# A language-model tower on one core: output projection and routing joined in one stage, ternary rows and weight splitting moved to other stages

## Chip, cores, metric

One Trainium2 chip, one core of it. The metric is the device time of one execution of the whole program in microseconds, the median of several runs.

## What is computed

Token ids of 4 sequences of 512 tokens go through two layers of width 256. Cut to what matters here:

```python
scale = 1.0 / max(mean(abs(table)), EPS)                      # the whole 32000 x 256 table
h = (clip(round(table * scale), -1, 1) / scale)[x]            # ternary rows of the tokens
h = h + attn0(layernorm(h))       # q, k, v = x @ Wq + bq, ...; causal softmax; y = o @ Wo + bo;
                                  # (y - mean(y)) * rsqrt(var(y) + EPS) * gamma + beta
h = h + ffn0(layernorm(h))        # gate: softmax(x @ gate_w.T + gate_b), the best 2 of 8 experts per token,
                                  # expert: relu(x @ w1[e] + b1[e]) @ w2[e] + b2[e], weighted and summed
h = h + attn1(layernorm(h))       # one Wqkv, relative position bias, softmax, out @ Wout + bout
h = h + ffn1(layernorm(h))        # three layers with weights of +1 and -1
```

## The kernel before

The program is a row of stages: embedding, projection to q, k and v, attention, output projection, routing, experts, then projection, attention and output projection of the second layer, and the layer with signs. A `Stage` (L62) owns its semaphores and buffers. When it opens, POOL releases each of its semaphores with one instruction (`begin`, L78 to L82) and all engines meet in a barrier; when its block ends, they meet again, after each engine has drained. Inside a stage each engine has its own list of instructions, written out by hand, with waits on semaphores; so what stands behind a waiting instruction on the same engine waits too. All plain transfers are issued by SP (one queue), the indirect ones by POOL (another queue). P is 128, TPS = 4 tiles of 128 tokens make a sequence, DC = 2 chunks of 128 make the width of 256.

**Embedding** (`embed_stage`, L109). SP loads the ids, then streams the table in 16 pieces of 2 MB through a ring of four slots; ACT sums the absolute values of slots 0 and 2, DVE those of 1 and 3. POOL gathers the 2048 token rows into `resid`. At the end of its list SP loads the projection's weights (`weights.load`, L168): three blocks, four columns of biases, one bias row on all partitions. When the mean is known (L222 to L234), ACT scales the rows of a sequence (L206), DVE makes -1, 0 and 1 of them in two instructions (L238, L243), and ACT multiplies by the step into `resid` (L210), for four sequences.

**Projection** (`qkv_stage`, L376), used twice. The weights are split into a rounded part `w_hi` (ACT, five instructions, L493 to L495) and a remainder `w_lo` (DVE, five, L545 to L555), the biases are scaled (L497). In the second layer DVE and ACT first add the two weighted expert rows of each token (`combine`, L571, `gate_second`, L501). Each sequence is normalised (`Norm`, L254: statistics on DVE, inverse deviation on POOL, rows on DVE), turned on PE (`Turn`, L299), split again, and multiplied. The products are split in three parts (L519 to L567), which SP stores to scratch memory (L639) for the attention stage.

**Output projection** (`rows_out_stage`, L1188), used twice. PE turns the attention's rows (L1244), ACT copies them out of PSUM (L1272), PE multiplies by the weights (L1254). With two pairs of banks for turned rows PE turns a sequence ahead. In the first layer DVE then adds the bias (L1281), takes statistics (L1289 to L1294), POOL makes the inverse deviation (L1228, L1231), and DVE scales by gamma and adds to `resid` (L1300, L1306). SP issues the loads of the experts' second weights (`prefetch`, 8 MB and more).

**Routing** (`route_stage`, L1359). `resid` is normalised again, with statistics and rows on DVE; SP stores the rows to `x_rows` (L1426); PE turns them (L1468), ACT copies them (L1511), PE makes the logits (L1479). Then a long chain of small DVE instructions (L1538 to L1620) picks two experts per token and gives each token a place in one of 39 tiles of 128 rows that belong to one expert each. At its end SP loads the first weights of the first two tiles (L1350) and POOL gathers their rows (`feed.gather`, L1354, called at L1452).

**Experts** (`experts_stage`, L1623). A loop over the 39 tiles: PE turns the gathered rows (L1696), makes the hidden layer (L1708) and the output (L1719); ACT applies the bias and relu (L1756), DVE copies (L1776, L1783), POOL gathers and scatters rows, SP loads first weights. SP also loads the weights of the second projection after the third tile's (L1658), and at the end the experts' rows (`mixture.load`, L1332).

The order of work around the change is thus set by hand on each engine, by SP's one queue, and by the barriers between the stages.

## Time and profile before

| what | value |
|---|---|
| time, median of 3 runs (lowest, highest) | 1297.64 us (1297.38, 1299.66) |
| the profiled execution's own time, its span | 1299.36 us, 1297.6 us |
| mean granted TensorE clock | 0.926 |
| busy: PE, PE's weight loads, DVE, ACT, POOL | 1008.1, 746.4, 681.8, 589.6, 218.8 us |
| DMA: moved, mean rate | 160.74 MB, 124 GB/s |

The span is the time from the first to the last instruction of the profiled execution, which is one of several runs. Busy times are those of the whole span; the stages have different limits, so what a change in one stage is worth is read from that stage. A timeline row gives the start, the time it took (several instructions of a kind are merged, xN), the engine, the line in the code, the operation, what it writes and reads, and in brackets how long the engine stood idle before it and what ended that. POOLq and SPq are the queues of instructions of POOL and SP, in which DMA issues, drains and semaphore instructions stand.

### The profile page before, as it was taken

The numbers are of one execution on the slowest core, as the hardware profiler recorded it, in microseconds if no ns is written. First come the engines' busy times: TensorE is split into PE (matmuls) and PEld (weight loads), VectorE is DVE, ScalarE is ACT, GpSimd is POOL, SyncE is SP. The second block draws the span as 40 slices with busy tenths as digits, with TensorE's granted clock in tenths as the row PEclk, the third lists the DMA queues.
The fourth block names the chain that finished last, engine by engine and source line by source line (L and its number), as shares of the span: only waits on it lengthen the run. The fifth ranks groups of instructions, "written<-read, shape, count | busy, mean of one in ns | idle before, by whom it ended". The sixth has DMA issues, their size and how long they took to land. (4 is left out here: it accounts for less than half of the span.)

```text
span 1297.6 us, 24160 instructions
## 1 busy us (share of the span) xinstructions
PE 1008.1 (78%) x8166; PEld 746.4 (58%) x8167; DVE 681.8 (53%) x1929; ACT 589.6 (45%) x1114; POOL 218.8 (17%) x321
## 2 busy tenths in 40 slices
PE   0004838888756099999999829599999998599998
PEld 0003703333346099999999728377777777354554
DVE  2448657777375611111111068599999994723432
ACT  2445315665511033232323234599999994312221
POOL 5002005433312022222222111030000000200000
PEclk9999958999985589999999959799999999799999
DMA  9980974410092255555455238734040002000000
GB/s 347 427 344 31 291 202 119 113 51 2 2 292 66 73 184 171 193 172 192 170 194 169 93 127 269 216 113 99 3 99 2 3 3 58 1 1 16 16 17 17
DMA packets 79854, 160.74 MB, mean 124 GB/s; under 512 B 18957, under 2 KB 59477, under 8 KB 76437
## 3 DMA queue, kind: packets, MB, share of 16 engines
q1 hardware_dynamic: 75252, 147.27, 34.7%
q0 software_dynamic: 4512, 12.33, 2.8%
q8 instruction: 50, 0.82, 0.3%
q14 instruction: 40, 0.32, 0.1%
HBM read 124.90 MB, written 34.47 MB: 123 GB/s over the span
## 5 line engine op out<-in xcount | busy, mean ns | idle before, releaser
L1756 ACT ACTIVATE experts_h_t<-experts_ps_h,b1c 128x128 f32<-128x128 f32 x312 | 88.9, 368 | 228.7 <-PE experts_ps_h L1708 228.7
L1129 DVE CUSTOM_DVE_ANT_0 attn_core_neg<-attn_core_ps_s,neg_rel 128x512 f32<-128x512 f32 x256 | 168.8, 681 | 13.9 <-PE attn_core_ps_s L1029 12.1
L1085 ACT ACTIVATE attn_core_prob<-attn_core_neg,attn_core_row_min 128x512 f32<-128x512 f32 x256 | 173.7, 716 | 5.2 <-DVE attn_core_row_min L1129 5.1
L1038 PE MATMUL attn_core_ps_t<-ident,attn_core_prob 128*128 128x128 f32 x1024 | 159.6, 279 | 0.6 <-ACT attn_core_prob L1085 0.4
L1708 PEld LDWEIGHTS experts_ps_h<-experts_x_t,feed_w_of 128*128 128x128 f32 x1248 | 147.5, 195 | 2.5 <-issue 0.6
L1708 PE MATMUL experts_ps_h<-experts_x_t,feed_w_of 128*128 128x128 f32 x1248 | 147.8, 278 | 0.3 <-DVE experts_x_t L1776 0.3
L1719 PE MATMUL experts_ps_y<-w_all,experts_h_t 128*128 x624 | 141.0, 380 | 0.0
L1038 PEld LDWEIGHTS attn_core_ps_t<-ident,attn_core_prob 128*128 128x128 f32 x1024 | 119.0, 142 | 35.7 <-ACT attn_core_prob L1085 24.8
L921 DVE CUSTOM_DVE_ANT_0 attn_core_junk<-attn_core_ps_s,neg_causal 128x384 bf16<-128x384 f32 (+3 forms) x256 | 113.7, 485 | 42.4 <-PE attn_core_ps_s L796 41.2
L1719 PEld LDWEIGHTS experts_ps_y<-w_all,experts_h_t 128*128 128x128 f32 x624 | 115.9, 191 | 13.9
L877 ACT ACTIVATE attn_core_prob_t<-attn_core_ps_t 128x1024 f32<-128x1024 f32 (+1 forms) x96 | 83.9, 878 | 67.9 <-PE attn_core_ps_t L820 66.8
L1029 PE MATMUL attn_core_ps_s<-attn_k,attn_q 96*128 96x512 bf16 x256 | 99.0, 388 | 15.4 <-PEq L82 15.4
L1867 PE MATMUL signs_ps_layer<-signs_ga_hi,signs_wb 128*128 128x512 f16 x256 | 97.2, 380 | 0.0
L1867 PE MATMUL signs_ps_layer<-signs_ga_lo,signs_wb 128*128 128x512 f16 x256 | 97.1, 379 | 0.0
L796 PE MATMUL attn_core_ps_s<-attn_k,attn_q 96*128 96x384 bf16 (+3 forms) x256 | 71.3, 326 | 30.1 <-DVE attn_core_mins L936 17.7
L1776 DVE COPY experts_x_t<-experts_ps_x 128x256 f32<-128x256 f32 x39 | 16.5, 425 | 139.1 <-PE experts_ps_x L1696 139.1
L1138 DVE COPY attn_core_prob_t<-attn_core_ps_t 128x512 f32<-128x512 f32 x128 | 87.8, 686 | 1.1 <-PE attn_core_ps_t L1038 1.1
L1783 DVE TENSOR_TENSOR experts_y<-experts_ps_y,b2r 128x256 f32<-128x256 f32 x39 | 16.6, 425 | 123.7 <-PE experts_ps_y L1719 123.7
L1093 ACT ACTIVATE attn_core_prob_t<-attn_core_ps_t 128x512 f32<-128x512 f32 x128 | 75.2, 588 | 7.5 <-PE attn_core_ps_t L1038 7.4
L251 PE MATMUL embed_ps_pmean<-embed_total,embed_ones 128*128 128x1 f32 x2 | 0.6, 349 | 94.7 <-DVE embed_total L222 94.7
L773 POOL TENSOR_SCALAR_AFFINE_SELECT attn_core_prob_t<-attn_core_prob_t 128x256 f32<-128x256 f32 (+1 forms) x96 | 46.3, 482 | 159.6 <-ACT attn_core_prob_t L877 159.3
L1680 POOL DMA_INDIRECT y_rows<-experts_y,scatter_row x39 | 38.5, 987 | 201.4 <-DVE experts_y L1783 201.4
(237 smaller groups left out, 1590.5 us busy)
## 6 DMA issues: line engine op xcount, KB each, us to landing
feed_w_of<-in_L_ffn_w SPq DMA_DIRECT2D x39, 1024.0 KB, 4.7
embed_ring<-in_L_tok_weight SPq DMA_DIRECT2D x16, 2000.0 KB, 14.9
qk_scratch<-attn_qk_parts SPq DMA_DIRECT2D x32, 384.0 KB, 4.4
attn_q<-qk_scratch SPq DMA_DIRECT2D x6, 1536.0 KB, 9.5
attn_k<-qk_scratch SPq DMA_DIRECT2D x6, 1536.0 KB, 16.1
qk_scratch<-attn_qk_parts SPq DMA_DIRECT2D x32, 256.0 KB, 4.4
w_all<-in_L_ffn_w SPq DMA_DIRECT2D x8, 1024.0 KB, 10.7
qk_scratch<-attn_qk_parts SPq DMA_DIRECT2D x32, 128.0 KB, 5.2
```

The lines of the kernel that those rows point to most:

```text
L877: nc.scalar.activation(prob_t[:, step % RING, heads[0]:heads[-1] + 1, 0:width].rearrange("p (x y) t -> p x y t", x=2), ps_t[fill % 2][:, : ...
L921: nc.vector.tensor_tensor_reduce(junk[:, n % JUNK, 0:width], scores_of(step, j), neg_causal[:, SEQ - width:], 1.0, BIG, ALU.add, ALU.min, ...
L1029: nc.tensor.matmul(ps_s[n % BANKS][:, 0:width[i]], q[b % 2][:, h, i * P:(i + 1) * P], k[b % 2][:, h, 0:width[i]], start=True, stop=True).t ...
L1038: last = nc.tensor.transpose(ps_t[n % BANKS][:, kt * P:(kt + 1) * P], prob[:, slot, kt * P:(kt + 1) * P], ident[:])
L1085: nc.scalar.activation(prob[:, slot, 0:width[i]], neg[:, slot, 0:width[i]], ACT.Exp, bias=row_min[:, slot:slot + 1], scale=-1.0).then_inc( ...
L1093: nc.scalar.activation(prob_t[:, n // 4 % 2, n % 4, 0:width[i]], ps_t[n % BANKS][:, 0:width[i]], ACT.Copy).then_inc(act_copied, 1)
L1129: nc.vector.tensor_tensor_reduce(neg[:, slot, 0:width[i]], ps_s[n % BANKS][:, 0:width[i]], neg_bias[:, lo:lo + width[i]], 1.0, BIG, ALU.ad ...
L1138: nc.vector.tensor_copy(prob_t[:, n // 4 % 2, n % 4, 0:width[i]], ps_t[n % BANKS][:, 0:width[i]]).then_inc(dve_copied, 1)
L1708: last = nc.tensor.matmul(ps_h[s][half][:, m, :], w1_of[:, s, c, at:at + P], x_t[:, s, c, :], start=c == 0, stop=c == DC - 1)
L1719: last = nc.tensor.matmul(ps_y[s][:], h_t[:, s, m, :], w2[:, bass.ds(e, 1), m, :].rearrange("p a n -> p (a n)"), start=m == 0, stop=m == H ...
L1756: last = nc.scalar.activation(h_t[:, s, m, :], ps_h[s][m // PER_BANK][:, m % PER_BANK, :], ACT.Relu, bias=b1c[:, bass.ds(e * HC + m, 1)])
L1867: last = nc.tensor.matmul(ps[m % 4][:], w[:, k, m * P:(m + 1) * P], src[x][:, k, :], start=k == 0 and x == 0, stop=k == chunks - 1 and x == 1)
```

## The change

1. The eight loads of the first projection's weights move from the end of SP's list in the embedding to its front, behind the ids. Both halves of the weight split move out of the projection stages: for the first layer into the embedding, ahead of the scan's first piece on ACT (`high`) and DVE (`low`); for the second layer into the expert stage, behind the third tile's relu on ACT and the second output rows on DVE. The unsplit weights lie in a buffer (`rows`) that is free then.
2. The ternary rows move from the end of the embedding into the first projection stage, ahead of the statistics. The rows of -1, 0 and 1 lie in the buffer of the values, which is not yet in use.
3. The first layer's output projection and the routing become one stage, `out_and_route_stage`; `rows_out_stage` stays for the second layer. The second norm's statistics follow the first on DVE, its inverse deviation and offset are made on POOL, its rows on ACT (`Identity` with scale and offset). Turned rows of either kind have one pair of banks. SP issues the prefetch ahead of the stores of `x_rows`.
4. The first two gathers move from the end of routing to the start of POOL's list in the expert stage.
5. In the second projection the weighted second rows are made in place. A ring of unused results in the causal attention has 6 slots, not 8.

```diff
@@ embed_stage: sync, scalar, vector
                              ).then_inc(ids_in, 16)
+                weights.load(sp)
                 for s in range(SLOTS):
...
-                weights.load(sp)
             def _(act):
+                weights.high(act)
                 with act.Fori(0, rounds) as i:
...
-                for b in range(SEQS + 1):
-                    if b < SEQS:
-                        if b >= 2:
-                            act.wait_ge(tern_ready, count(b - 1))
-                        nc.scalar.activation(scaled[:, b % 2], chunk(b), ACT.Copy, scale=scale[:, 0:1]
-                                             ).then_inc(scaled_ready, 1)
...
             def _(dve):
+                weights.low(dve)
                 with dve.Fori(0, rounds) as i:
@@ Projection
+    def high(self, act):
+        nc = self.nc
+        act.wait_ge(self.loaded, 16 * self.loads)
+        for i, scale in enumerate(self.SCALE):
+            for c in range(DC):
+                nc.scalar.activation(self.in_order(self.hi, c, i * D), self.by_dim(self.wf, c, i * D), ACT.Copy,
+                                     scale=scale).then_inc(self.hi_ready, 1)
+        nc.scalar.activation(self.hi[:, :, 2 * D:], self.wf[:, :, 2 * D:], ACT.Copy).then_inc(self.hi_ready, 1)
...
+    def low(self, dve):
+        nc = self.nc
+        dve.wait_ge(self.loaded, 16 * self.loads)
...
@@ qkv_stage: scalar
+                if ternary:
+                    scaled_rows(0)
+                    scaled_rows(1)
+                    ternary_rows(0)
+                    scaled_rows(2)
+                    ternary_rows(1)
+                    scaled_rows(3)
                 turn.on_scalar(nc, act, 0)
...
+                if ternary:
+                    ternary_rows(2)
+                    ternary_rows(3)
@@ qkv_stage: vector
+                def statistics(b):
+                    if ternary:
+                        dve.wait_ge(rows_done, count(b + 1))
+                    norm.statistics(nc, dve, tile, b)
...
+                for b in range(2):
+                    if mixture:
+                        combine(b)
+                        statistics(b)
+                    if ternary:
+                        thresholds(b)
+                if ternary:
+                    statistics(0)
+                    statistics(1)
                 normalise(0)
-                if not mixture:
-                    low_weights()
+                if ternary:
+                    thresholds(2)
+                    thresholds(3)
                 turn.on_vector(nc, dve, 0)
@@ out_and_route_stage (new): sync, gpsimd
                 sp.dma_start(gw[:], gate_w).then_inc(loaded, 16)
                 sp.dma_start(gb[:], row_on_all_partitions(gate_b, E)).then_inc(loaded, 16)
+                for on_chip, dram, arrived in prefetch:
+                    sp.dma_start(on_chip, dram).then_inc(arrived, 16)
                 for b in range(SEQS):
                     sp.wait_ge(row_ready, count(TPS * b + TPS))
...
+                def second_norm(b):
+                    nonlocal steps
+                    seq = slice(TPS * b, TPS * b + TPS)
+                    inverse_deviation(mv2, mv2_ready, var_eps2, rstd2, pool_step, b)
+                    pool.tensor_tensor(low[:, seq], mv2[:, seq, 0], minus_one[:, 0:1].to_broadcast([P, TPS]), ALU.mult
+                                       ).then_inc(pool_step, 1)
+                    steps += 2
+                    pool.wait_ge(pool_step, count(steps))
+                    pool.tensor_tensor(offset[:, seq], low[:, seq], rstd2[:, seq], ALU.mult).then_inc(norm2_ready, 1)
...
-                for t in range(2):
-                    feed.gather(pool, t)
@@ out_and_route_stage: tensor
+                def turn(b):
+                    if b:
+                        pe.wait_ge(x_ready, count(DC * b))
...
+                def project(b):
+                    pe.wait_ge(x_ready, count(DC * b + DC))
+                    for j in range(TPS):
+                        if b and j % 2 == 0:
+                            pe.wait_ge(y_left, count(TPS * (b - 1) + j + 2))
...
+                turn(0)
+                turn(1)
+                project(0)
+                turn(2)
+                project(1)
+                turn(3)
+                turn_gate()
+                project(2)
+                turn_normed(0)
+                project(3)
+                for b in range(SEQS):
+                    logits(b)
+                    if b + 1 < SEQS:
+                        turn_normed(b + 1)
@@ out_and_route_stage: scalar, vector
+                for b in range(SEQS):
+                    rows_turned(b)
...
+                for b in range(SEQS):
+                    normed_rows(b)
+                    normed_turned(b)
...
+                def add_normed(b):
...
+                    dve.wait_ge(added, count(TPS * b + TPS))
+                    statistics(stats2, mv2, stats2_ready, mv2_ready, lambda j: resid[:, TPS * b + j, :], b)
...
+                for b in range(SEQS):
+                    leave_psum(b)
                     if b:
+                        add_normed(b - 1)
+                add_normed(SEQS - 1)
@@ experts_stage: gpsimd, scalar, vector
             def _(pool):
+                for t in range(2):
+                    feed.gather(pool, t)
                 pool.wait_ge(x_ps, count(1))
...
                 for t in range(FIRST):
                     relu(t, t % 2, t < 2)
+                next_weights.high(act)
...
                     rows_of_output(t - 1, (t - 1) % 2, 0, True)
+                next_weights.low(dve)
                 with dve.Fori(1, TURNS + 1) as u:
```

## Rows read from the trace of the kernel before

**Rows 1.** Stretches: length, busy PE, PEld, DVE, ACT, POOL; clock; DMA share; GB/s

```profile
2.90:90.00 87.10, 0.00 (x0) 0.00 (x0) 30.24 (x7) 34.16 (x20) 16.97 (x20) 1.00 1.00 410
400.00:416.00 16.00, 16.00 (x77) 16.00 (x77) 1.80 (x6) 2.85 (x6) 1.18 (x5) 0.50 0.20 68
783.00:820.00 37.00, 30.05 (x176) 26.58 (x174) 24.44 (x42) 15.67 (x28) 1.64 (x1) 0.96 1.00 312
```

**Rows 2.** Timeline: end of the embedding, start of the first projection

```profile
96.11 2.19 ACT L206 ACTIVATE embed_scaled<-resid,embed_scale 128x1024 f32<-128x1024 f32 x2 [7.18 <-DVE embed_step L234]
...
101.37 1.13 ACT L210 ACTIVATE resid<-embed_tern,embed_step 128x1024 f32<-128x1024 f32 x1
...
103.58 0.69 DVE L238 TENSOR_SCALAR embed_below<-embed_scaled 128x1024 f32<-128x1024 f32 x1
104.31 1.23 DVE L243 SCALAR_TENSOR_TENSOR embed_tern<-embed_scaled,embed_below 128x1024 f32<-128x1024 f32 x1
105.56 1.15 ACT L210 ACTIVATE resid<-embed_tern,embed_step 128x1024 f32<-128x1024 f32 x1 [0.93 <-DVE embed_tern L243]
...
109.86 1.40 DVE L273 BATCH_NORM_STATS2 attn_qkv_stats<-resid 128x6 f32<-128x256 f32 x4 [4.33 <-PEq L82]
...
111.46 1.37 DVE L273 BATCH_NORM_STATS2 attn_qkv_stats<-resid 128x6 f32<-128x256 f32 x4
...
114.35 2.07 DVE L549 SCALAR_TENSOR_TENSOR attn_qkv_w_lo<-attn_in_wf,attn_qkv_w_hi 128x256 fp32r<-128x256 f32 x4
...
116.93 1.29 DVE L341 TENSOR_TENSOR attn_qkv_x_lo<-attn_qkv_ps_turned,attn_qkv_x_hi 128x512 fp32r<-128x512 f32 x2
```

**Rows 3.** Timeline: first output projection, then routing up to its logits

```profile
354.97 3.58 PE L1244 MATMUL attn_out_ps_x<-ident,rows 128*128 128x128 f32 x16 [2.54 <-PEq L82]
...
367.07 3.62 PE L1254 MATMUL attn_out_ps_y<-attn_out_wf,attn_out_x_t 128*128 128x256 f32 x16
...
371.72 1.42 DVE L1281 TENSOR_TENSOR attn_out_y<-attn_out_ps_y,attn_out_bias 128x256 f32<-128x256 f32 x4
...
378.05 1.42 DVE L1281 TENSOR_TENSOR attn_out_y<-attn_out_ps_y,attn_out_bias 128x256 f32<-128x256 f32 x4
...
392.22 1.04 POOL L287 TENSOR_TENSOR route_rstd<-route_var_eps,route_minus_half 128x4 f32<-128x4 f32 x1
...
394.82 1.94 PE L1468 MATMUL route_ps_x<-ident,rows 128*128 128x128 f32 x8 [1.45 <-DVE rows L294]
...
396.80 1.09 ACT L1511 ACTIVATE attn_v_rows<-route_ps_x 128x512 f32<-128x512 f32 x2 [3.21 <-PE route_ps_x L1468]
...
409.38 6.83 PE L1479 MATMUL route_ps_l<-route_gw_t,attn_v_rows 128*128 128x8 f32 x32
```

**Rows 4.** Routing's end (line views: ns, start us; landings), then PE's first expert work

```profile
L1419 POOLq DRAIN  x1: 7797/7797/7797, 445.7 to 445.7; - x1
...
L1354 POOL DMA_INDIRECT feed_x_in<-x_rows,gather_row x39: 946/970/1119, 445.5 to 718.1; - x39
...
DMA to landing us min/median/max: 2.6/2.8/7.1
...
454.94 1.09 PE L1696 MATMUL experts_ps_x<-ident,feed_x_in 128*128 128x128 f32 x4 [10.92 <-PEq L82]
```

**Rows 5.** Timeline: ACT in the expert stage, behind the third tile's activations

```profile
478.69 1.14 ACT L1756 ACTIVATE experts_h_t<-experts_ps_h,b1c 128x128 f32<-128x128 f32 x4 [4.32 <-PE experts_ps_h L1708]
```

**Rows 6.** Second projection: semaphores released as it opens, then DVE's first sums

```profile
L81 POOLq EVENT_SEMAPHORE  x27: 17/17/17, 751.0 to 753.0; - x27
...
756.75 1.67 DVE L574 SCALAR_TENSOR_TENSOR resid<-attn_v_rows,gates,resid 128x256 f32<-128x256 f32 x4
```

**Rows 7.** Timeline of SP's queue: bias loads in the embedding, weight loads in the experts

```profile
77.32 8.30 SPq L367 DMA_DIRECT2D attn_in_bias<-in_L_attn_bq  x2
...
463.48 0.47 SPq L361 DMA_DIRECT2D attn_in_wf<-in_L_attn_Wqkv  x1
...
466.79 0.46 SPq L369 DMA_DIRECT2D attn_in_bv<-in_L_attn_bqkv  x1
```

More of the change, by code:

```diff
@@ L106, in zero_sem, with embed_stage @@
         return self.zero_sems[-1]
-def embed_stage(nc, ids, table, resid, rel_bias, ident, neg_causal, neg_rel, weights):
+def embed_stage(nc, ids, table, resid, rel_bias, ident, neg_causal, neg_rel, weights, ternary):
     st = Stage(nc, "embed")
@@ L1465, in turn, with turn_gate, turn_normed @@
+                def turn_gate():
+                    pe.wait_ge(loaded, count(32))
+                    for c in range(DC):
+                        last = nc.tensor.transpose(ps_w[:, c, :], gw[:, c * P:(c + 1) * P], ident[0:E, 0:E])
+                    last.then_inc(gw_ps, 1)
+                def turn_normed(b):
+                    if b:
+                        pe.wait_ge(z_ready, count(DC * b))
                     pe.wait_ge(row_ready, count(TPS * b + TPS))
```

443 lines of the change are left out of this document (229 added, 214 removed).

## Prediction, made before the changed kernel was run

> **What bounds the kernel now.** I read three views in this order: busy time by stretch, to see which engine or transfer sets each stage; the order of time at the seams the diff touches, to see what the next stage waits for; and the line view of barriers, semaphores and gathers. The table scan is a stream: from 2.9 to 90 us the DMA engines are 1.00 busy at 410 GB/s, while ACT and DVE are busy some 35 to 39% of it. The projection stages end on their stores (DMA 1.00 from 783 to 820). In the routing stage PE is busy for all of 16 us at a granted clock of 0.50, which is 1.2 GHz [rows 1]. What the diff touches lies between such stretches. Behind the scan, the ternary rows take ACT and DVE from 96.11 to 106.71 (105.56 + 1.15), and the projection stage opens at 109.86 [rows 2]. The output stage opens at 354.97 and works DVE, one round of 6.33 us a sequence (378.05 - 371.72); routing then normalises the same rows again, and its last logits end at 416.21 (409.38 + 6.83) [rows 3]. From there to about 445.5 a chain of small DVE operations runs that the diff leaves alone. Then POOL drains for 7.80 us behind its two gathers, and the first expert transpose begins only at 454.94 [rows 4]. The expert stage is PE's: ACT has 4.32 us of idle time ahead of a tile's activations [rows 5]. The second projection opens at about 753.3, but its first row sum on DVE starts at 756.75, behind the splitting of the weights [rows 6].
>
> **Part A: embedding and first projection.** Removed from the embedding: 96.11 to 106.71, 10.6 us. Added to the projection: ACT's order (scale 0, scale 1, rows 0, scale 2, rows 1) is the order of before, so the rows of sequence 1 are ready 6.39 us after the first scale (101.37 + 1.13 - 96.11). Their statistics start about 6.5 us after the stage opens, where they started 1.6 us after it (111.46 - 109.86): +4.9. Two more sets of thresholds (103.58 to 105.54, 1.96 each, 3.92) then stand on DVE where the low weights took 2.58 (114.35 to 116.93): +1.34 [rows 2]. So +6.24 in the projection, and 0.08 for one semaphore more (27 releases take 2.0 us, 0.08 each [rows 6]). The scales and rows of sequences 2 and 3 on ACT, and both halves of the weight split (on ACT and DVE ahead of the scan's first piece), lie beside other work.
>
> The price is the order on SP: eight loads now stand ahead of the scan's first piece, the gathers and bias row aside. Six such loads took SP 3.77 us in the expert stage (463.48 to 467.25); the two further weight blocks cost about 0.51 each, so 4.8 us [rows 7]. As the scan is bound by DMA, this comes out at its end, less what the indirect gathers on POOL's queue move meanwhile. Two gathers of 128 KB are 0.6 us at 410 GB/s, hence +4.2. Lower bound: all the time is filled but for the weights themselves, about 0.9 MB or 2.2 us. Upper bound of this case: 4.8 us. ACT and DVE wait for the weights before their first piece; the split is 2.76 us on DVE (the same five instructions [rows 2]) and about as much on ACT, ended before a first piece that comes 4 us later than now. A = 4.2 - 10.6 + 6.24 + 0.08 = **-0.1 us** (-2.1 to +0.5).
>
> **Part B: output projection and routing in one stage.** The stage opens later, as it releases 33 semaphores, not 11: 22 x 0.08 = 1.7 us, so at 356.7. The turned rows now have one pair of banks, so the second turn waits for the copies of the first: turn 1.94, copies 1.09, turn 1.94, product 3.62 and up to 0.7 of it at the low clock, last bias 0.8. Statistics of sequence 0 start 10.1 us after the opening. A DVE round is then 6.33 + 1.6 for the second statistics (111.46 - 109.86 [rows 2]), 7.93; four of them less one bias step of 1.42 are 30.3, so 40.4 if DVE never waits. It waits 1.2 for the second product, which needs DVE's bias steps. It also waits for the fourth: on PE project(3) is queued behind the turn of sequence 0's normed rows, and these come by way of DVE, POOL and ACT. After an idle PE (about 7 us) project(3) takes between 3.62 and twice that: 2.1 to 4.4 us. DVE ends at 43.7 to 46. The tail: POOL 1.04 for the power and three small steps of at most 0.35 each, 2.0; ACT's four rows, taken as DVE's four products of the same shape, 1.67 [rows 6]; turn 1.94; copies 1.09; logits 3.42 (6.83 for two sequences); 1.5 because PE still has the logits of sequence 2. Together 11.6. Logits end 55.3 to 57.6 after 356.7, at 412.0 to 414.3, against 416.21 [rows 3]: -1.9 to -4.2. I take the cautious end, as every hand-over between engines costs a little that this sum leaves out: B = **-2.0 us**. Bounds: 0 (0.2 us lost at each of some ten hand-overs) and -8.5 (below). SP issues the prefetch of the second expert weights ahead of the four row stores; these are due after 380 us and awaited only before the expert weights, at the chain's end, so nothing stands on it. The gate's turn sits in PE's slack before project(2).
>
> A rule is weighed here. PE was busy for all of 16 us of turns and logits at 0.50 [rows 1]. The Trainium skill (TensorE: Matmul & The Clock Gate, section What's actually happening) says that the low clock is the default and that activity of the engine releases it. By this rule the merged stage, in which PE pauses less, would run its tail at the high clock; by the row it would not. The sum above goes by the row.
>
> **Part C: the gathers move into the expert stage.** The routing stage's last POOL work is then long done, and its drain goes. The drain began at 445.7; with a little for SP's second load of expert weights the stage ends at about 445.9, an estimate. The seam from the end of the drain (453.5) to PE's start (454.94) is 1.4 us, so the experts open at 447.3. POOL then issues two gathers, about 1 us each and 0.3 between them, the second at 448.6. From issue to landing a gather takes 2.6 to 7.1 us, median 2.8; the 7.1 is the first one here, beside the weight loads [rows 4]. With 2.8 PE starts at 451.6 (-3.3); with 7.1 at 455.9 (+1.0). The two weight loads, 2 MB issued just before 445.9, are over by about 451 at the scan's rate (4.9 us), so it is nearer the median: C = **-2.5 us**.
>
> **Part D: splitting the second projection's weights among the experts.** ACT gets about 2.8 us between two tiles, in an idle time of 4.32 [rows 5]; DVE's 2.76 falls in a like gap of a PE-bound loop, once. I cost it at 0; with the cover gone, or the loads late, PE would wait for at most what exceeds the gap, 1 to 2 us. The shorter junk ring is rewritten by DVE alone and adds no wait: 0.
>
> **Part E: second projection.** DVE's first row sum moves from 756.75 to the opening at 753.3, where ACT gates the second rows beside it: -3.4; three semaphores fewer: -0.24 [rows 6]. The first 1 MB of rows must have landed; it was requested before the seam. E = **-3.6 us** (0 to -3.7).
>
> **Sum.** -0.1 - 2.0 - 2.5 + 0 - 3.6 = -8.2 us. The profiled execution took 1299.36 us (span 1297.6, 1.76 around it), which is 1.72 above the median of the runs, 1297.64. So 1291.2 for an execution like the profiled one, and **1289.4 us** as median.
>
> **Rivals.** (1) *The clock stays high.* If PE keeps 2.4 GHz through the merged stage, project(3) costs 3.62, each turn about 1.0, the logits about 1.8: DVE waits 2.1 us less and the tail is about 4 us shorter, B = -8.5, 1282.9 us. The rule cited in part B is this case. For it: the output stage's products took 3.62 a sequence, the shorter end of project(3) above [rows 3]. Against: 16 busy us at 0.50 [rows 1]. Chance 0.12.
>
> (2) *Gains swallowed by transfers.* The gathers land as late as the slowest does now (C = +1.0), and the second projection, whose stores keep DMA at 1.00 for 37 us [rows 1], ends where it did (E = 0): 1289.4 + 3.5 + 3.6 = 1296.5. For it: those two rows; against E = 0: the first store itself waits for DVE, which starts earlier. Chance 0.15, or part of it.
>
> (3) *Slower: the loads hold SP.* Ahead of the scan the bias loads may issue as badly as two of them did behind it, 8.30 us [rows 7]. Four are 16.6, and with weights and row 18.6 instead of 4.8: +13.8, 1303.2 us. It decides the sign from a hold of 13.0 us on (4.8 + 8.2). For it: every piece of the scan stands behind these loads on one queue. Against: the 8.30 fell while SP's queue was full of scan pieces, and six such loads took 3.77 behind an emptier queue. Chance 0.08. (That the change does not do what it says can be left out: each instruction of the sum stands in the diff.)
>
> **How the numbers follow.** Forecast 0.65, rivals 0.12, 0.15 and 0.08. A difference of 0.2% (2.6 us) is about what a measurement can tell from no change, so faster means below 1295.0 and slower above 1300.2. Forecast and rival 1 are faster, and two fifths of rival 2, where only one of its halves comes true: 0.83. The rest of rival 2 and a little of rival 3 are within 0.2%: 0.10. Slower: 0.07. The range reaches down to rival 1 and up to rival 2, 1282.5 to 1296.5; the bounds of A and C lie within. Left out: rival 3, and a few cases below rival 1.
>
> **What would show it.** Right: the scan ends some 4 us later and the first projection's products begin within 1 us of before; the logits are ready 2 us earlier counted from the output stage's seam; POOL's drain at the end of routing is under 1 us and the experts start 2 to 3 us sooner after scatter rows are known; PE's tile rhythm in the experts does not change; the first sum of the second projection starts at its opening. Wrong: a granted clock of 1.00 in the logits, a scan later by over 6 us, gathers landing over 5 us after issue, or PE idle in the experts while ACT waits for weights.

## The result, and the profile after

The changed kernel takes 1293.33 us (median of 5 runs, 1292.94 to 1293.90), the kernel before 1299.65 in the runs beside it: a ratio of 0.9956, with a 95% interval of 0.9941 to 0.9970. So it is faster by some 6 us, 4 to 8. The forecast was 8.2 us less, 1289.4 us from a base of 1297.64; of the 3.9 us between it and 1293.33, 2.0 are the base, which is 1299.65 in these runs. The profiled execution took 1292.94 us, its span is 1290.8 us, the mean granted clock 0.931.

The table splits both programs at the same events, read from the timelines (landings from the waits of the engine that uses them); "before again" is a second profile of the unchanged kernel, from the experiments. Times are in us.

| stretch | before | before again | after |
|---|---|---|---|
| start to the last table piece's landing | 89.93 | 90.60 | 95.75 |
| to the first projection's first product | 28.43 | 28.42 | 23.80 |
| to the first attention's opening | 58.05 | 57.81 | 55.94 |
| to the output projection's opening | 178.46 | 178.33 | 180.81 |
| to the end of the last logits | 61.34 | 62.35 | 58.08 |
| to the end of the scatter rows | 29.31 | 29.31 | 29.17 |
| to PE's first expert transpose | 9.41 | 10.29 | 8.08 |
| to the experts' last product | 285.89 | 285.93 | 284.77 |
| to the second projection's first product | 29.74 | 29.74 | 26.24 |
| to the second attention's opening | 59.10 | 59.04 | 61.15 |
| to the layer with signs | 279.95 | 280.07 | 279.05 |
| to the last computing instruction | 184.23 | 184.23 | 184.23 |

First the stretches of the changed kernel that answer to [rows 1] (length; busy PE, PEld, DVE, ACT, POOL; clock; DMA share; GB/s), with one from the start of the scan.

```profile
2.90:95.70 92.80, 0.00 (x0) 0.00 (x0) 32.94 (x12) 32.44 (x24) 17.59 (x20) 1.00 0.96 391
8.00:16.00 8.00, 0.00 (x0) 0.00 (x0) 2.29 (x5) 2.91 (x7) 6.17 (x7) 1.00 0.83 288
401.00:414.40 13.40, 10.90 (x48) 10.03 (x48) 0.42 (x6) 4.12 (x8) 1.58 (x4) 0.50 0.23 78
776.00:815.00 39.00, 29.33 (x175) 25.38 (x173) 24.02 (x42) 15.61 (x28) 0.81 (x1) 0.98 1.00 304
```

The scan no longer fills the DMA engines from its start, the tail of the merged stage still runs at 1.2 GHz (0.50), and the second projection still ends on full DMA engines. Next, SP's queue at the start of the embedding.

```profile
2.63 1.03 SPq L353 DMA_DIRECT2D rows<-in_L_attn_Wq  x1
...
4.73 1.44 SPq L359 DMA_DIRECT2D attn_in_bias<-in_L_attn_bq  x2
6.21 1.24 SPq L359 DMA_DIRECT2D attn_in_bias<-in_L_attn_bk  x2
...
7.99 2.22 SPq L152 DMA_DIRECT2D embed_ring<-in_L_tok_weight  x4
```

The first table piece is issued at 7.99 us, where it was 2.87, and the bias loads take 0.6 to 0.7 us each, not the 4 us of [rows 7]. The next rows answer to [rows 2]: the end of the scan, then the first projection, put together from the timelines of DVE, ACT and PE.

```profile
95.88 4.32 DVE L199 TENSOR_REDUCE embed_part<-embed_ring 128x4000 f32 x1 [5.17 <-DMA embed_ring<-in_L_tok_weight]
...
105.09 2.19 ACT L512 ACTIVATE attn_qkv_scaled<-resid,ternary_scale 128x1024 f32<-128x1024 f32 x2 [10.28 <-PEq L82]
...
111.60 0.72 DVE L258 BATCH_NORM_STATS2 attn_qkv_stats<-resid 128x6 f32<-128x256 f32 x2
...
119.55 1.22 PE L473 MATMUL attn_qkv_ps_qk<-attn_qkv_x_hi,attn_in_hi 128*128 128x512 f32 x2 [3.86 <-DVE attn_qkv_x_lo L326]
```

The last sum waits for its piece until 95.88. The stage opens at 105.0; the statistics of sequence 1 start 6.6 us later (6.5 forecast), the first product at 119.55 (118.36 before). The merged stage, against [rows 3]:

```profile
356.40 0.87 PE L1470 MATMUL route_ps_x<-ident,rows 128*128 128x128 f32 x3 [4.25 <-PEq L82]
...
387.20 0.76 DVE L1596 TENSOR_TENSOR attn_v_rows<-route_ps_y,attn_out_bias 128x256 f32<-128x256 f32 x2 [1.30 <-PE route_ps_y L1480]
388.86 0.76 DVE L1596 TENSOR_TENSOR attn_v_rows<-route_ps_y,attn_out_bias 128x256 f32<-128x256 f32 x2 [0.90 <-PE route_ps_y L1480]
...
401.13 1.94 PE L1497 MATMUL route_ps_z<-ident,rows 128*128 128x128 f32 x8 [5.97 <-ACT rows L1558]
401.19 0.28 DVE L1588 BATCH_NORM_AGGREGATE route_mv<-route_stats 128x2 f32<-128x6 f32 x3
...
404.08 2.06 ACT L1558 ACTIVATE rows<-resid,route_offset,route_rstd 128x256 f32<-128x256 f32 x4
...
404.25 3.58 PE L1507 MATMUL route_ps_l<-route_gw_t,attn_v_rows 128*128 128x8 f32 x16 [1.17 <-ACT attn_v_rows L1566]
407.68 1.95 PE L1497 MATMUL route_ps_z<-ident,rows 128*128 128x128 f32 x8
410.80 3.58 PE L1507 MATMUL route_ps_l<-route_gw_t,attn_v_rows 128*128 128x8 f32 x16 [1.17 <-ACT attn_v_rows L1566]
```

PE stood idle for 4.25 us ahead of the stage (2.54 before). DVE waits 1.30 and then 0.90 us for the two halves of the fourth product and ends at 401.47, 45.2 us after the opening. PE then comes out of 5.97 us of idle time into the low clock, and the last logits end at 414.38. The seam to the experts, against [rows 4], and POOL's drain at the end of routing (line view: ns, start us):

```profile
442.43 1.59 SPq L1317 DMA_DIRECT2D feed_w_of<-in_L_ffn_w  x2
...
446.16 1.12 POOL L1321 DMA_INDIRECT feed_x_in<-x_rows,gather_row  x1 [42.88 <-POOLq L82]
447.58 0.95 POOL L1321 DMA_INDIRECT feed_x_in<-x_rows,gather_row  x1 [0.30 <-issue]
...
451.63 1.09 PE L1799 MATMUL experts_ps_x<-ident,feed_x_in 128*128 128x128 f32 x4 [9.46 <-DMA feed_x_in<-x_rows,gather_row]
```

```profile
L1395 POOLq DRAIN  x1: 309/309/309, 403.0 to 403.0; - x1
```

The drain of 7.80 us is gone, but PE now waits for the first gather itself, until 5.5 us after its issue. Last, the split among the experts and the second projection, against [rows 5, 6]:

```profile
469.82 2.23 ACT L375 ACTIVATE attn_in_hi<-rows 128x256 fp32r<-128x256 f32 x4
...
474.27 0.88 ACT L1859 ACTIVATE experts_h_t<-experts_ps_h,b1c 128x128 f32<-128x128 f32 x3 [1.52 <-PE experts_ps_h L1811]
...
748.92 1.67 DVE L585 SCALAR_TENSOR_TENSOR resid<-attn_v_rows,gates,resid 128x256 f32<-128x256 f32 x4 [11.95 <-PEq L82]
...
762.64 1.22 PE L473 MATMUL attn_qkv_ps_qk<-attn_qkv_x_hi,attn_in_hi 128*128 128x512 f32 x2 [2.01 <-DVE attn_qkv_x_lo L326]
...
787.66 0.69 ACT L542 ACTIVATE attn_qk_parts<-attn_qkv_ps_qk,attn_in_bias_q 128x512 bf16<-128x512 f32 x1 [2.66 <-DMA qk_scratch<-attn_qk_parts]
...
790.98 0.73 PE L473 MATMUL attn_qkv_ps_qk<-attn_qkv_x_hi,attn_in_hi 128*128 128x512 f32 x2 [2.13 <-DVE attn_qkv_x_lo L326]
```

ACT is done with the split and still waits 1.52 us for PE. The first sum starts at the opening (748.8). But at 787.66 ACT has waited 2.66 us for a store to free its buffer; the turned rows of the next sequence are queued behind that wait on ACT, and PE stands still for 2.13 us.

### The profile page after: what moved, and what is told of

Its sections match the earlier page's. It is cut to its first block and busy times, and to the rows that moved or that the text cites. A ratio compares the mean times of both kernels' runs of the same rounds, so it can differ in the third digit from the quotient of the medians.

```text
span 1290.8 us, 24128 instructions
## 1 busy us (share of the span) xinstructions
PE 1007.4 (78%) x8166; PEld 741.2 (57%) x8167; DVE 677.0 (52%) x1917; ACT 594.2 (46%) x1127; POOL 221.9 (17%) x329
```

## The experiments

All times are medians beside runs of the kernel before; "the changed kernel" is 1293.33 us.

**The weight loads behind the table's first pieces.**

```diff
-                weights.load(sp)
                 for s in range(SLOTS):
                     sp.dma_start(ring[:, s, :], pieces_of[:, 0, s, :]).then_inc(piece_in[s], 16)
+                weights.load(sp)
...
-                weights.high(act)
-                with act.Fori(0, rounds) as i:
+                summed(0)
+                summed(1)
+                weights.high(act)
+                with act.Fori(2, rounds) as i:
+                    summed(i)
```

(and `low` on DVE alike.)

> The changed kernel, with the eight loads of the first projection's weights issued behind the first four pieces of the table instead of ahead of them, and with both halves of the weight split on ACT and DVE behind the second turn of the scan. Theory (order on SP): in the changed kernel the first piece is issued at 7.99 us and the last lands at 95.75, against 2.87 and 89.93 before, so the loads' place alone shifts the whole scan. Here the first piece is issued at about 2.6 us, the last lands at 90 to 91, and the time falls by about 5 us against the changed kernel, to about 1288.5 us. Rival (transfers): what makes the scan late is moving the weights and the small pieces of the biases, wherever they stand; then the last piece still lands after 94 us and the time falls by less than 1.5 us.

1288.29 us (1287.48 to 1288.67), ratio 0.9916 (0.9903 to 0.9928): 5.0 us less than the changed kernel. SP's queue, and DVE's last sum:

```profile
2.63 2.68 SPq L151 DMA_DIRECT2D embed_ring<-in_L_tok_weight  x4
...
6.97 18.71 SPq L369 DMA_DIRECT2D attn_in_bias<-in_L_attn_bq  x2
...
92.73 4.32 DVE L203 TENSOR_REDUCE embed_part<-embed_ring 128x4000 f32 x1 [5.17 <-DMA embed_ring<-in_L_tok_weight]
```

The last piece lands at 92.59, between the two theories: of the 5.82 us by which the changed kernel's scan is late, 3.16 are the loads' place and 2.66 stay although the pieces come first: the loads still move within the scan, where in the kernel before they stood at its end. The other profiles agree: the last piece lands at 95.4 to 96.5 us in the nine with the loads first, at 92.3 to 92.6 in the three with the pieces first, and at 89.9 and 90.6 in the kernel before. The time fell by more than these 3.16, as the seam to the experts was 0.6 and the attention 1.3 us shorter in this profile, though the edit leaves both alone. The two loads of one bias took 18.7 us on SP behind 8 MB of pieces, and 1.44 ahead of them.

**The output projection and the routing as two stages.** The old `rows_out_stage` (its branch for the first layer) and `route_stage` in place of the merged one, the gathers left in the expert stage:

```diff
-            out_and_route_stage(nc, "route", ident, output, resid, rows, loads, ...)
+            rows_out_normed_stage(nc, "attn0_out", ident, output, resid, prefetch=loads)
+            route_stage(nc, "route", ident, resid, rows, ...)
```

> The changed kernel, with the first output projection and the routing as the two stages that they were before (the first gathers stay in the expert stage); it gives the price of the merge alone. Theory (a small gain, as the traces say): from the end of the first attention to the last logits the changed kernel takes 62.2 us and the kernel before 63.8; so this one takes about 63.8 and the time rises by about 1.5 us, to 1294.9. Rival (the merge gives more than the two traces show, as its later opening hides part of it): the rise is 4 us or more. Other rival (the merge gives nothing, the two traces differ by chance): the rise is under 0.5 us.

1294.43 us (1290.75 to 1295.50), ratio 0.9953 (0.9939 to 0.9967). From the opening to the last logits it takes 62.37 us, 4.3 more than merged, and the stage opens 0.6 to 2.2 us sooner (178.60 us after the attention's opening, against 179.22 to 180.81 with the merged stage). Both together, from the attention's last work on PE to the last logits: 64.80 us here, 63.78 and 64.80 in the two profiles of the kernel before, 62.1 to 63.4 in the seven of a merged stage without added products. So the merge is worth some 2 us. The rise of 1.1 us in time fits the theory's 1.5, but five runs of this kernel spread over 4.7 us, so "nothing" is not excluded by the time alone; the stretches of the traces carry the term.

**The clock of the merged stage.** Products of the identity with itself into an unused part of PSUM, laid into PE's pauses; first too many, then too few, then fitted:

```diff
+                def warm(n):
+                    pe.wait_ge(gw_ready, count(1))
+                    for _ in range(n):
+                        nc.tensor.matmul(ps_c..., ident[:], ident[:], start=True, stop=True)
...
                 project(2)
+                warm(28)
                 turn_normed(0)
                 project(3)
                 for b in range(SEQS):
+                    if b:
+                        warm(4)
                     logits(b)
+                    if b < 2:
+                        warm((8, 20)[b])
```

> The changed kernel, with 136 further products of the identity on PE in the merged stage, whose results nobody reads: 56 ahead of the first turn of normed rows, 72 ahead of the third and 8 ahead of the fourth, where PE paused for 6.9 and 6.0 us. Theory (the clock is lost in PE's pauses, the first rival of the prediction): with the pauses filled the granted clock stays at 1.00 to the end of the logits, the transposes take 0.11 us apart instead of 0.21, and the logits end 5 to 6 us sooner after the stage's opening (52 to 53 us instead of 58.1): about 1288 us. Rival (the clock is low for another reason, as PE was busy for 16 us at 0.50 before): the clock still falls to 0.50, the added products take twice their time and stand in front of the turns, and the logits end up to 6 us later: up to 1299 us.

> The changed kernel, with 52 further products of the identity on PE in the merged stage, whose results nobody reads: 28 ahead of the first turn of normed rows, 24 ahead of the third. The run with 136 of them showed that one takes 0.226 us (112 records of 0.113 for 56), twice what was planned, so that they stood in front of the turns, but that the granted clock then stayed at 1.00 to the last logits. Theory (the clock is lost in the two pauses, and the tail pays for it): 6.3 and 5.4 us of products fit into the pauses of 6.9 and 6.0 us; the clock stays high, and the logits end 4 to 6 us sooner after the stage's opening than in the changed kernel (52 to 54 us instead of 58.1): 1287.5 to 1289.5 us. Rival (what the fast clock gives, the waits for POOL and ACT take back): the products are fast but the logits end less than 2 us sooner, as the normed rows come by way of DVE, POOL and ACT: 1291.5 or more.

> The changed kernel, with further products of the identity on PE in the merged stage, laid into all its pauses: 28 ahead of the first turn of normed rows, 8 ahead of the second, 20 ahead of the third, and 4 ahead of each sequence's logits but the first, 0.23 us each at the fast clock. With 136 products and no pause the granted clock stayed at 1.00 and the part from the third turn to the last logits took 10.3 us, 1.9 of it added products, against 13.25 at 0.50; with 52 the clock fell to 0.56 behind two pauses left open (2.0 and 1.2 us). Theory (the clock is lost in the pauses and can be kept): the clock stays at 1.00 from the second output product on, and the logits end 53 to 55 us after the opening instead of 58.1: 1288.5 to 1290.5 us. Rival (the filling can't be fitted): the clock falls in one of the stretches all the same, or the products stand in front of the rows, and the logits end 57 us or more after the opening.

With 136 products: 1304.98 us (1303.63 to 1311.46). Two of its stretches, and the logits of the third sequence:

```profile
376.00:384.00 8.00, 8.00 (x74) 8.00 (x73) 7.88 (x30) 2.07 (x4) 3.04 (x6) 1.00 1.09 348
408.00:416.00 8.00, 8.00 (x73) 7.80 (x71) 0.00 (x0) 0.00 (x0) 0.00 (x0) 1.00 0.01 2
```

```profile
417.22 1.95 PE L1507 MATMUL route_ps_l<-route_gw_t,attn_v_rows 128*128 128x8 f32 x16 [1.18 <-ACT attn_v_rows L1574]
```

In these two stretches PE never pauses and has 2.4 GHz (1.00); the logits take 1.95 us, not 3.58. But the clock is not high throughout: from 396 to 400 us it was 0.67 while PE ran added products without a pause. And one product took 0.226 us, twice what I had planned with, so that they delayed the turns: the theory on the clock held in part, the time did not. With 52 products: 1294.59 us (1291.62 to 1296.64); the clock fell to 0.56 from 392 to 400 us, so the run does not decide. Fitted: 1287.93 us (1287.37 to 1290.24), ratio 0.9912 (0.9899 to 0.9925), the logits 53.88 us after the opening instead of 58.08:

```profile
384.00:392.00 8.00, 7.59 (x63) 7.14 (x61) 7.84 (x31) 3.16 (x6) 3.04 (x6) 1.00 1.08 356
392.00:400.00 8.00, 8.00 (x59) 8.00 (x59) 5.63 (x24) 2.13 (x5) 3.74 (x8) 0.79 0.24 79
400.00:410.00 10.00, 8.04 (x56) 7.70 (x54) 1.10 (x4) 4.38 (x9) 0.00 (x0) 0.83 0.16 52
```

Of the 4.2 us, 2.0 lie ahead of DVE's end (43.2 us after the opening, not 45.2, as DVE no longer waits for the fourth product) and 2.2 in the tail behind it (10.7 us, not 12.9). Even so the clock is not at 1.00 all the time: from 392 to 396 us it was 0.61, with PE busy all through and a wait of only 0.28 us shortly before. So PE's pauses are not all that lowers it; what else does stays open.

**When the gathers land.** Three edits of one place: the second tile's first weights are requested when the expert stage opens; when both gathers have landed; and, with the edit of the first experiment, when POOL has issued both.

```diff
                 for t in range(2):
                     feed.gather(pool, t)
+                pool.memset(issued[:], 0.0).then_inc(gathers_issued, 1)
...
+                sp.wait_ge(gathers_issued, count(1))
+                feed.weights(sp, 1, 1)
                 for t in range(2, FIRST):
                     first_weights(t, t % 2)
```

> The changed kernel, with the first weights of the second tile loaded at the start of the expert stage instead of at the end of routing. Theory (contention): the first gather takes over 5 us from issue to landing because 2 MB of expert weights are in flight beside it; with 1 MB it lands within about 3.5 us, and PE's first expert transpose comes about 6 us after the scatter rows are known instead of 8.1: about 2 us less, 1291.3 us. Rival (the gather's own latency, or the barrier): the landing still takes 5 us or more, the first transpose comes at most 0.5 us sooner, and the time stays within 1 us of 1293.3. It is slower if the second tile's products have to wait for their weights: then PE shows an idle stretch before them.

1293.58 us (1292.41 to 1294.64): no gain. The load was issued at 445.88, between the gathers (445.80 and 447.22), so it was beside them as before; the run told nothing of contention.

> The changed kernel, with the first weights of the second tile requested in the expert stage only when the first two gathers have landed. In the run with that load at the stage's start it was issued at 445.88 us, between the two gathers, and was in flight beside them as before, so that run did not separate the two theories. Theory (contention): without that load the first gather lands within 3.5 us of its issue instead of 5, and PE's first expert transpose comes about 6 us after the scatter rows are known instead of 7.6 to 8.1; the products of the second tile may wait a little for their weights. Together 1 to 2 us less than 1293.3. Rival (the gather's own latency at the start of the stage): the transpose still comes 7.4 us or more after the scatter rows, and the time stays, or rises by the wait for the second tile's weights.

1295.15 us (1293.15 to 1298.87). PE's first expert transpose came 5.62 us after the scatter rows, as the first theory has it, but the experts took 290.35 us: the load requested at 451.76 landed 8.4 us later.

> The changed kernel, with the weight loads behind the first four pieces of the table and the split behind the scan's second turn, and with the second tile's first weights requested in the expert stage only once POOL has issued the first two gathers. Theory (contention is by order in the queues): the gathers stand ahead of that load and PE's first expert transpose comes 5.4 to 6.4 us after the scatter rows are known instead of 7.5 to 8.1, without the wait for the second tile's weights that cost 5 us when they were requested after the landing; the experts take 285 us as before. With the 5.0 us of the other run, about 7 us less than the changed kernel: 1286.3 us. Rival (the load takes the gathers' bandwidth wherever it is issued): the transpose still comes 7.4 us or more after the scatter rows, and the time stays at 1288.3.

1290.33 us (1288.07 to 1291.79), 2.0 more than with the first experiment's edit alone. Here POOL's signal was an instruction of its sequencer (`sem_inc` in place of the `memset` of the diff), which ran ahead of the second gather:

```profile
438.40 4.87 SPq L1327 DMA_DIRECT2D feed_w_of<-in_L_ffn_w  x2
...
443.24 0.94 POOL L1331 DMA_INDIRECT feed_x_in<-x_rows,gather_row  x1 [0.31 <-issue]
...
445.41 0.66 PE L1812 MATMUL experts_ps_x<-ident,feed_x_in 128*128 128x128 f32 x2 [7.27 <-DMA feed_x_in<-x_rows,gather_row]
448.47 0.69 PE L1812 MATMUL experts_ps_x<-ident,feed_x_in 128*128 128x128 f32 x2 [2.39 <-DMA feed_x_in<-x_rows,gather_row]
```

The second load was issued at 442.88 (its row ends at 443.27). The gather issued ahead of it was there after 3.6 us, the one behind it after 5.2, and PE waited 2.39 us for that one; the experts took 288.48 us. The DMA queues (packets, MB, share of the 16 engines; q1 is SP's, q0 POOL's), from 445.2 to 447.3 us and then from 447.3 to 449:

```profile
q1 hardware_dynamic: 214, 0.88, 101.6%
...
q0 software_dynamic: 88, 0.25, 44.9%
q1 hardware_dynamic: 23, 0.03, 4.6%
```

In the first of these stretches SP's load alone moves and fills the engines; the late gather, issued 2 us ahead of it, moves nothing until the load is nearly over.

**Three edits together.**

> The changed kernel with three edits: the weight loads behind the first four pieces of the table and the split behind the scan's second turn, the added products in the pauses of the merged stage that kept the clock up, and the second tile's first weights requested only when a small operation on POOL behind the second gather has run. In the run before, the signal for that load came from POOL's sequencer, and the load was issued at 442.88 us, ahead of the second gather (443.24), which landed 5.2 us after its issue while the first had landed within 3.6; PE waited 2.4 us for it. Theory (a gather is late exactly when a weight load was issued ahead of it): both gathers land within 3.5 us, PE's first expert transpose comes 5.4 to 6.4 us after the scatter rows without the 2.4 us of idle time behind it, the experts take 285 us, and with 5.0 and 4.2 us from the other two edits the time is 1282 us. Rival (the load then comes too late, or the gathers are late all the same): the experts take 287 us or more, or the transpose comes after 7.4 us, and the time is 1284 or more.

1282.28 us (1281.51 to 1283.65), ratio 0.9873 (0.9856 to 0.9890): faster than both kernels, by 11 us against the changed one.

```profile
437.58 1.12 POOL L1331 DMA_INDIRECT feed_x_in<-x_rows,gather_row  x1 [40.25 <-POOLq L82]
439.01 0.95 POOL L1331 DMA_INDIRECT feed_x_in<-x_rows,gather_row  x1 [0.30 <-issue]
439.96 0.11 POOL L1796 MEMSET experts_issued<- 128x1 f32 x1
...
440.89 0.66 PE L1823 MATMUL experts_ps_x<-ident,feed_x_in 128*128 128x128 f32 x2 [6.99 <-DMA feed_x_in<-x_rows,gather_row]
441.78 0.69 PE L1823 MATMUL experts_ps_x<-ident,feed_x_in 128*128 128x128 f32 x2 [0.23 <-DMA feed_x_in<-x_rows,gather_row]
```

Both gathers are there 2.8 to 3.3 us after their issue, the transpose comes 5.61 us after the scatter rows, and the experts take 285.06 us.

**The weight split back in the second projection** (`high` and `low` called at its start):

> The changed kernel, with both halves of the second projection's weight split back at the start of that projection, ahead of the gates on ACT and of the sums on DVE; it gives the price of parts D and E. Theory (the sums' early start is real and most of it is lost again in the stores): from the experts' last product to the projection's first product it takes 3.2 us longer (29.4 instead of 26.2), but from there to the second attention's opening 2 us less (59.1 instead of 61.1, as in the kernel before), so the time rises by about 1.2 us, to 1294.5. Rival (the whole early start counts, the longer stores have another cause): the projection still takes 61 us to the opening, and the time rises by 3.2, to 1296.5. Other rival: the split costs PE something among the experts, so their time falls by 0.5 us or more here.

1296.17 us (1294.51 to 1297.60): 2.8 more than the changed kernel. DVE's first sum, and PE's first product:

```profile
752.53 1.67 DVE L586 SCALAR_TENSOR_TENSOR resid<-attn_v_rows,gates,resid 128x256 f32<-128x256 f32 x4
```

```profile
766.23 1.22 PE L473 MATMUL attn_qkv_ps_qk<-attn_qkv_x_hi,attn_in_hi 128*128 128x512 f32 x2 [2.01 <-DVE attn_qkv_x_lo L326]
```

To the first product it takes 29.57 us (26.24), from there to the attention 61.37: the first rival. The early start is worth 3.3 us, and the longer stores are not its consequence. The experts took 284.86 us, so the split among them costs nothing.

**The ternary rows back in the embedding:**

> The changed kernel, with the ternary rows back at the end of the embedding. Theory (the sum of part A, less the loads): from the last table piece to the projection's first product it takes 4.3 to 4.7 us longer than the 23.8 us of the changed kernel, and from there to the first attention's opening the 55.4 to 56.6 us of the changed kernel or the 58.1 of the one before; the time rises by 4.5 to 6.5 us, to 1298 to 1300. Rival (the rows are hidden either way behind the stores that end the projection): the first product comes later, but the attention opens at most 2 us later, and the time rises by less than 2 us.

1296.05 us (1294.36 to 1298.08): 2.7 more, less than expected. The first product comes 27.39 us after the scan (3.6 more); the other 1.0 us of the 4.6 is left, by difference, for the weight split's move. The attention opens 56.03 us after it, so the stretch of 58 us of the kernel before has not come back with the rows.

**The kernel before once more:**

> The kernel before once more, to see which differences between the two traces are the change and which are chance: in one trace of before and in eight of the changed kernel and its variants the first projection takes 58.1 us from its first product to the attention's opening against 55.4 to 56.6, and the second 59.1 against 60.6 to 61.5. Theory (the stores' rhythm differs from program to program, and is kept by each): 57.5 to 58.5 and 58.6 to 59.6 again, and 9.2 to 9.6 us from the scatter rows to PE's first expert transpose. Rival (it differs from execution to execution): at least one of the first two falls into the range of the changed kernel. The time stays at 1297.5 to 1301.5.

1299.82 us (1297.83 to 1302.42). The projections take 57.81 and 59.04 us again, so their lengths go with the program (55.4 to 56.9 and 60.6 to 62.2 in the twelve profiles of the changed kernel and its variants); the gathers' seam took 10.29 us, more than expected. ACT's idle time ahead of the first of a product's three parts, as a group of the line view (busy, mean ns; idle time and what ended it), in the first and the second projection, before (again) and after:

```profile
L519 ACT ACTIVATE attn_qk_parts<-attn_qkv_ps_qk,attn_qkv_bias_q 128x512 bf16<-128x512 f32 x16 | 11.0, 688 | 32.4 <-DMA qk_scratch<-attn_qk_parts 18.9 <-PE attn_qkv_ps_qk L459 13.4
...
L519 ACT ACTIVATE attn_qk_parts<-attn_qkv_ps_qk,attn_qkv_bias_q 128x512 bf16<-128x512 f32 x16 | 11.0, 686 | 25.0 <-DMA qk_scratch<-attn_qk_parts 16.0 <-PE attn_qkv_ps_qk L459 9.0
```

```profile
L542 ACT ACTIVATE attn_qk_parts<-attn_qkv_ps_qk,attn_in_bias_q 128x512 bf16<-128x512 f32 x16 | 11.0, 688 | 29.0 <-DMA qk_scratch<-attn_qk_parts 17.6 <-PE attn_qkv_ps_qk L473 11.3
...
L542 ACT ACTIVATE attn_qk_parts<-attn_qkv_ps_qk,attn_in_bias_q 128x512 bf16<-128x512 f32 x16 | 11.0, 686 | 26.6 <-DMA qk_scratch<-attn_qk_parts 18.0 <-PE attn_qkv_ps_qk L473 8.3
```

In the first projection ACT waits 1.3 us less for stores, in the second 2.0 more.

## Why the prediction held as a whole, and where its steps missed

Between the two profiled executions the spans differ by 6.8 us. From the table: +1.2 to the first product, -2.1 in the rest of the first projection, +2.4 to the output stage's opening (1.7 of it semaphores), -3.3 in the merged stage, -0.1, -1.3 at the gathers, -1.1 in the experts, -3.5 to the second projection's first product, +2.1 in the rest of it, -0.9 from there to the layer with signs.

The forecast's four terms came out 3.0 us short (+1.2 for -0.1, -1.5 for -2.0, -1.3 for -2.5, -3.5 for -3.6), and changes that no step had gave 1.6 us of it back. That the total came within 1.4 us is in part luck.

**Part A** missed in a term, the scan's delay: +4.2 forecast, 5.8 measured. SP's hold is 5.1 us (7.99 - 2.87), near the 4.8 of the sum. What failed is the step that gave 0.6 us back for what other transfers move meanwhile: the scan is late by 0.7 us more than the hold, not by 0.6 less. The stream starts no better for the delay: in the 8 us behind the first piece's issue the DMA engines moved 288 GB/s at a share of 0.83, some of it still the weights, and 306 at 0.94 in the kernel before. How the 0.7 us divide was not tried. Moving the ternary rows and the split gave 4.63 us (28.43 to 23.80) against 4.28 forecast. So A was +1.2 us, above its bound of +0.5, and the first product is 1.2 us later, not within 1 us of before.

**Part B** held in its steps up to DVE's end: 1.7 us of semaphores, DVE's end 45.2 us after the opening (43.7 to 46), its waits for the fourth product 2.2 us, at the low end of 2.1 to 4.4. The tail took 12.9 us, not 11.6. PE sets it: the third sequence's turn begins only at 401.13, and from there PE works through two sequences. The last rows are ready at 406.14 (404.08 + 2.06), but their turn starts at 407.68, right behind the third's logits, 6.2 us after DVE's end where the sum had 5.2 (2.0 + 1.67 + 1.5). From the attention's last work on PE to the logits it is 63.78 us before (352.43 to 416.21) and 62.24 after (352.14 to 414.38), -1.5 for -2.0; over all the profiles above it is some -2.

**Part C** was over-sized: -1.3 between these two profiles, for -2.5 (9.41 and 10.29 us in the kernel before, 7.5 to 8.2 in eight profiles with both loads ahead of the gathers). The drain went as forecast; the step that failed is the landing of 2.8 us. The first gather took 5.5, one of the forecast's own signs of being wrong, because the loads of expert weights issued just ahead of it were in flight. The two last gather experiments show it: of two gathers in one run the one behind the load is late, and with both ahead of it both are early. With that order the term is 9.41 to 5.61, -3.8; PE then starts with the first gather (440.89), where the sum had it wait for the second.

**Part D** held: the rhythm of two tiles is 14.49 us before and after. The experts' gain of 1.1 us, uncosted, lies in the first two tiles (10.75 to 9.63 us): from 2.1 to 5.1 us behind PE's first transpose the granted clock was 0.50 before and 0.75 after. Why it rose sooner stays open.

**Part E** held at its place (-3.5 for -3.6) and is real by the undo, but from its first product on the second projection took 2.1 us longer, and the first projection 2.1 us less, which no step had. The undos show that neither the split nor the ternary rows set these lengths. The trace shows how a store can hold the stage up, ACT waiting for a store of its one buffer per product while the next sequence's rows stand behind it; what shifts the stores from program to program stays open, as do 0.6 us in the first attention. The 0.9 us lie in the second output projection, 22.02 us before and 21.11 after from its opening to the next. Its first turns and products had a clock of 0.77 before and 1.00 after; in two variants they had 0.73 and the stage took 22.22, so this is no effect of the change that could be counted on.

**The rivals.** The clock did not stay high: 0.50 from 401 to 414.4. Its price was forecast at 6.5 us (8.5 - 2.0), and the filled pauses gave 4.2: 2.0 of the 2.1 for DVE's wait, and 2.2 of the 4 for the tail, where the clock was low again for a part. The Trainium skill (TensorE: Matmul & The Clock Gate, section What's actually happening) says that activity releases the low clock. The run with 136 products agrees in both stretches shown (1.00), but not from 396 to 400 us, where PE was as busy at 0.67. The merged stage itself is not such a case, as PE has 5.97 us of idle time ahead of its tail. Of the second rival one half came true in part, the gather's landing (5.5 us, between 2.8 and 7.1); the other did not, as the second projection's early start was not lost in its stores. Slower by SP's hold did not come: 5.1 us, far below the 13.0 at which the sign turns.

## What to carry to other kernels

A load put ahead of a stream on the same queue costs its issue time and, besides, what its own small transfers take from the stream; put it behind the first pieces, and its consumer some turns later. When a wait at a barrier is taken away, ask what the next engine then waits for, and which transfer was issued just ahead of that one. A stage that hands rows from engine to engine makes PE pause, and the clock of what follows can be part of the price.

## What the runs showed of the hardware that I had not expected

The same two bias loads took 1.44 us to issue on SP with three weight blocks and no table piece ahead of them, 8.30 at the end of the scan and 18.71 behind four table pieces.

A gather issued 0.4 us behind a 1 MB load landed 5.2 us later, 0.3 us after that load (448.42, 448.10); the ones issued ahead of a load were there after 2.8 to 3.6. The Trainium skill (DMA: Bandwidth & Descriptors, section Queues, rings and completion order) says that a DMA engine takes its queues in turn, packet by packet. By that rule the gather, on POOL's queue, would have had its turns beside the load; in this trace it had none up to 447.3 us, when the load was nearly over. The scan of the kernel before has such turns, but late: its first gather was issued at 5.64 us, up to 10 us SP's queue moved 113 packets and POOL's none, and from 10 to 14 us each moved 101.

A load that waited for a signal of POOL's sequencer was issued at 442.88, ahead of the gather (443.24) that stands before the signal in POOL's list; a signal of a `memset` came behind its gather (439.96 and 439.01).
